# A fused graph kernel: in the edge pass of its third layer, products, copies and one register read are placed elsewhere, and ScalarE weights the one-hots

## The diff under test

Five things are changed in the edge pass with `edge_net`. The added products of `Soon` stand 7 tiles behind the point at which their rows are due, instead of 1, and the widening copies avoid the tiles at which the layernorm's ScalarE work stands. That layernorm is placed one sixteenth later. ScalarE copies the sums and applies the sigmoid ahead of its two DMA issues. The one-hots are weighted by four ScalarE multiplications with a scale per partition, right behind the sigmoid, instead of one VectorE multiplication. Each engine reads the slot of a block's rows once, ahead of the wait for the data.

```diff
@@ -67,6 +67,7 @@
 SOON_SLOTS = 8
 SOON_SHEETS = 3
 SOON_LAG = 8
+SOON_AFTER = 7
 FAR = 1e6
 LN_EPS = 1e-5
 L2_EPS = 1e-12
@@ -508,20 +509,25 @@
                 ready = [FIRST_GROUP[SOON_PARTS[q + 1] + 1] * GROUP for q in range(len(SOON_SIZES))]
                 end = TURNS * RING
                 self.pe_at, self.act_at, self.dve_at, self.clear_at = {}, {}, {}, {}
+                self.norm_at = {FIRST_GROUP[i] * GROUP + j for i in range(STEPS) for j in range(STEP_GROUPS[i] * GROUP)
+                                if (j + 1) * RING // (STEP_GROUPS[i] * GROUP) >= 14}
                 made_at = []
                 for q, n in enumerate(SOON_SIZES):
                     mine = [k for k, (u, _, _) in enumerate(self.pieces) if self.units[u][0] == q]
                     for m, k in enumerate(mine):
                         u, lo, _ = self.pieces[k]
-                        at = (min(ready[q] + 1 + m * (ready[q + 1] - ready[q]) // len(mine), end - 1)
+                        at = (min(ready[q] + SOON_AFTER + m * (ready[q + 1] - ready[q]) // len(mine), end - 1)
                               if q + 1 < len(SOON_SIZES) else end)
                         made_at.append(at)
                         self.pe_at.setdefault(at, []).append(k)
                         before = max(at - SOON_LAG, made_at[self.freed(k)] + 1 if u >= 2 else 0)
-                        before += before % GROUP == 0
+                        other = before
+                        while other % GROUP == 0 or other in self.norm_at:
+                            other += 1
+                        before = other if other <= at - 4 else before + (before % GROUP == 0)
                         self.act_at.setdefault(min(before, end), []).append(k)
                     if q >= 2:
-                        self.clear_at[ready[q - 1] + 5] = q
+                        self.clear_at[ready[q - 1] + SOON_AFTER + 3] = q
                 for n in range(len(self.units)):
                     late = made_at[self.last_piece[n]] + 3
                     late += late % GROUP == 3
@@ -836,14 +842,22 @@
                             g, q = divmod(k, GROUP)
                             if edge_net and q == 0:
 
-                                if g % 2 == 0:
-                                    load_rel(i + 1, g // 2)
-                                load_window(i + (g + 2) // GROUPS, (g + 2) % GROUPS)
                                 if i * GROUPS + g >= 1:
                                     copy_sums(i * GROUPS + g - 1)
                                 act.wait_ge(sem["dot_done"], i * GROUPS + (g + 1))
                                 nc.scalar.activation(weight[:, g % 2, :], dot[:, g % 2, :], ACT.Sigmoid,
                                                      bias=b2).then_inc(sem["weight_done"], 1)
+                                act.wait_ge(tiles_done, i * RING + GROUP * (g + 3))
+                                act.wait_ge(onehot_ready, i * 2 + (g // 2 + 1))
+                                act.wait_ge(sem["weight_done"], i * GROUPS + (g + 1))
+                                j = g * GROUP % HALF
+                                for q in range(GROUP):
+                                    last = nc.scalar.mul(onehot_w[:, g % 2, q, :], onehot[:, g // 2, j + q, :],
+                                                         weight[:, g % 2, q:q + 1])
+                                last.then_inc(sem["weighted"], 1)
+                                if g % 2 == 0:
+                                    load_rel(i + 1, g // 2)
+                                load_window(i + (g + 2) // GROUPS, (g + 2) % GROUPS)
 
                         if loop == "edges":
                             if edge_net:
@@ -887,6 +901,8 @@
 
                             n = i * (2 * GROUPS) + 2 * g
                             k = g * GROUP
+                            if n:
+                                dve.wait_ge(sem["dot_done"], i * GROUPS + g)
                             dve.wait_ge(sem["z_done"], i * GROUPS + (g + 1))
                             nc.vector.tensor_tensor(hidden[:, :, :], zt[:, g % 2, :, :], ring[:, k:k + GROUP, 0:D],
                                                     ALU.subtract).then_inc(sem["net_own"], 1)
@@ -901,14 +917,6 @@
 
                         def tile(i, k, ahead=True):
                             g, q = divmod(k, GROUP)
-                            if edge_net and q == 0:
-
-                                dve.wait_ge(sem["weight_done"], i * GROUPS + (g + 1))
-                                dve.wait_ge(tiles_done, i * RING + GROUP * (g + 3))
-                                j = g * GROUP % HALF
-                                nc.vector.tensor_tensor(onehot_w[:, g % 2, :, :], onehot[:, g // 2, j:j + GROUP, :],
-                                                        weight[:, g % 2, :].unsqueeze(2).to_broadcast([P, GROUP, WIN]),
-                                                        ALU.mult).then_inc(sem["weighted"], 1)
                             if q == 0 and g % 2 == 0:
 
                                 one_hots(i + g // 2, 1 - g // 2)
@@ -2044,14 +2052,13 @@
             def __init__(self, w4, b4):
                 self.w4, self.b4 = w4, b4
 
-            def slot_of(self, eng, i, c):
-
+            def slot_of(self, eng, i):
 
                 if not self.in_pass:
-                    return self.rows[0][:, 0, c, :]
+                    return [self.rows[0][:, 0, c, :] for c in range(2)]
                 q = group_of_part(i)
                 slot = eng.value_load(soon_slot[0:1, i + 1:i + 2], min_val=0, max_val=SOON_SLOTS - 1)
-                return self.rows[q % 2][:, bass.ds(slot, 1), c, :].rearrange("p o d -> p (o d)")
+                return [self.rows[q % 2][:, bass.ds(slot, 1), c, :].rearrange("p o d -> p (o d)") for c in range(2)]
 
             def buffers(self, tmp):
                 s = {n: tmp.enter_context(sbuf(n, [P, w])) for n, w in
@@ -2080,12 +2087,13 @@
                 m.apart()
                 nc.scalar.copy(acc[:, 0, blk], zeros[:, :])
                 m.done("cleared", nc.scalar.copy(acc[0:1, 1, blk], zeros[0:1, :]))
-                yield 13
-                yield from self.norm_act(m, s["x"][:, :], s["st"], s["h2"][:, :], 14)
+                yield 14
+                yield from self.norm_act(m, s["x"][:, :], s["st"], s["h2"][:, :], 15)
+                high, _ = self.slot_of(act, i)
                 m.need(self.act, "h_row")
                 if self.in_pass and i in SOON_PARTS:
                     act.wait_ge(self.sem["rows_clear"], group_of_part(i) + 1)
-                m.done("high", nc.scalar.copy(self.slot_of(act, i, 0), s["h2"][:, :]))
+                m.done("high", nc.scalar.copy(high, s["h2"][:, :]))
 
             def on_dve(self, dve, m, i, b, added):
                 s, p = self.b
@@ -2104,11 +2112,11 @@
                                                                scalar=node_deg[:, bass.ds(b, 1)], in1=s["u"][:, :],
                                                                op0=ALU.mult, op1=ALU.add), wait=True)
                 m.done("new_x", nc.vector.tensor_tensor(s["x"][:, :], s["x"][:, :], s["v"][:, :], ALU.add), wait=True)
-                yield from self.norm_dve(m, s["x"][:, :], s["st"], 13)
+                yield from self.norm_dve(m, s["x"][:, :], s["st"], 14)
+                high, low = self.slot_of(dve, i)
                 yield 15
                 m.need(self.act, "high")
-                m.done("low", nc.vector.tensor_tensor(self.slot_of(dve, i, 1), s["h2"][:, :],
-                                                      self.slot_of(dve, i, 0).bitcast(FP), ALU.subtract))
+                m.done("low", nc.vector.tensor_tensor(low, s["h2"][:, :], high.bitcast(FP), ALU.subtract))
 
             def on_pe(self, pe, m, i, b, added):
                 s, p = self.b
```

## The computation

```python
def _L2_gnn_ref(x, src, dst, W1, b1, W2, b2, W4, b4):
    theta = x[dst] - x[src]
    w = jax.nn.sigmoid(jax.nn.relu(theta @ W1 + b1) @ W2 + b2)
    w_theta = w * theta
    agg = jax.ops.segment_sum(w_theta, dst, num_segments=n_nodes)
    indeg = jax.ops.segment_sum(jnp.ones((dst.shape[0], 1), x.dtype), dst, num_segments=n_nodes)
    return agg + indeg * (x @ W4 + b4)
```

```python
    for i in range(NUM_LAYERS):
        agg = jax.ops.segment_sum(x[src], dst, num_segments=N) / denom
        ...
```

## Where the time went without the edit

| What | Value |
|---|---|
| Time, median of 3 runs | 6645.01 us |
| Profiled execution, its own time | 6639.79 us |
| Its span in the trace | 6638.0 us |
| Mean granted TensorE clock | 0.912 of full |
| PE, DVE, ACT, POOL busy in the span | 5921.8, 4109.4, 2771.1, 2524.6 us |
| First and last sigmoid of the edge pass (`weight`, L845) | at 4459.1 and 5730.8 us |

### Profiler output for the unedited kernel

One profiled execution on the slowest core, in us unless ns is written; L12 is line 12 of the kernel. 1 busy time (PEld: TensorE's weight loads), 2 busy tenths in 40 slices (PEclk: granted clock), 3 DMA queues, 4 the chain that ended last, 5 costly groups with the idle time before them and its releaser, 6 DMA issues. The chain is left out here.

```text
span 6638.0 us, 135673 instructions
## 1 busy us (share of the span) xinstructions
PE 5921.8 (89%) x44527; PEld 4671.8 (70%) x44527; DVE 4109.4 (62%) x11591; ACT 2771.1 (42%) x6865; POOL 2524.6 (38%) x2576
## 2 busy tenths in 40 slices
PE   3999986999999799999889999978888888669999
PEld 1555554777777688888778888856655566459998
DVE  6777754666666456566556666657677766445544
ACT  3555542344333233333234444433445445434444
POOL 0000000000000677777477777747666666100000
PEclk6999997999999899999999999985788878759999
DMA  5444436555553666666476666645666666327776
GB/s 143 138 127 133 122 112 213 192 178 174 177 181 109 194 187 186 185 186 187 126 219 189 191 191 190 192 135 151 186 189 194 191 190 196 110 81 242 244 263 224
DMA packets 749485, 1163.85 MB, mean 175 GB/s; under 512 B 248209, under 2 KB 574901, under 8 KB 746738
## 3 DMA queue, kind: packets, MB, share of 16 engines
q1 hardware_dynamic: 536674, 511.71, 24.9%
q0 software_dynamic: 147392, 438.33, 23.6%
q10 hardware_dynamic: 64720, 205.13, 9.2%
HBM read 982.50 MB, written 172.42 MB: 174 GB/s over the span
## 5 line engine op out<-in xcount | busy, mean ns | idle before, releaser
L805 POOL DMA_INDIRECT ring<-parts,src_idx x1664 | 1629.3, 979 | 650.1 <-issue 470.7
L805 POOL DMA_INDIRECT ring<-rows_yh,src_idx x832 | 827.9, 995 | 487.9 <-issue 227.4
L1454 PEld LDWEIGHTS hid<-agg,big 128*128 128x128 f32 x6272 | 740.0, 192 | 39.8 <-issue 35.2
L1454 PE MATMUL hid<-agg,big 128*128 128x128 f32 x6272 | 757.1, 276 | 0.0
L1345 ACT ACTIVATE strong<-hid,s_b 128x128 f32<-128x128 f32 x1568 | 446.5, 368 | 643.2 <-PE hid L1454 640.6
L2975 PE MATMUL agg_ps<-worked,halved 128*128 128x448 f32 x2688 | 573.3, 371 | 0.0
L2975 PEld LDWEIGHTS agg_ps<-worked,halved 128*128 128x128 f32 x2688 | 503.3, 190 | 41.2
L574 PE MATMUL soon_ps<-soon_worked,soon_rows 128*128 128x448 f32 x1344 | 448.3, 460 | 56.7 <-DVE soon_rows L2110 30.7
L928 DVE TENSOR_TENSOR acc<-acc,sums 128x128 f32 x416 | 120.3, 289 | 582.9 <-PE sums L959 461.5
L959 PEld LDWEIGHTS sums<-onehot,ring 128*128 128x128 bf16 x9984 | 357.1, 99 | 155.4 <-issue 82.0
L959 PE MATMUL sums<-onehot,ring 128*128 128x64 bf16 x9984 | 379.0, 194 | 81.0 <-DMA ring<-parts,src_idx 78.5
(11 more groups left out here) (477 smaller groups left out, 12034.9 us busy)
## 6 DMA issues: line engine op xcount, KB each, us to landing
acc<-adj SPq DMA_DIRECT2D x294, 784.0 KB, 9.7
rows_ring<-halves SPq DMA_DIRECT2D x98, 896.0 KB, 6.6
soon_staged<-adj ACTq DMA_DIRECT2D x84, 784.0 KB
adj<-big ACTq DMA_DIRECT2D x7, 5488.0 KB
adj<-acc ACTq DMA_DIRECT2D x7, 5488.0 KB
relb<-rel_rows ACTq DMA_DIRECT2D x106, 256.0 KB
ring<-parts,src_idx POOLq DMA_INDIRECT x1664
parts<-cut SPq DMA_DIRECT2D x98, 192.0 KB, 1.9
```

Of the source, the lines that this page charges most:

```text
L805: nc.gpsimd.indirect_dma_start(ring[:, k, 0:YH] if edge_net else ring[:, k, :], None, table, bass.IndirectOffsetOnAxis(ap=src_idx[:, i * R ...
L1454: ins = nc.tensor.matmul(p["hid"][:, bank_at, j * P:(j + 1) * P], w["s1"][:, k, e, j * P:(j + 1) * P], s["agg"][:, k, :], start=(k == 0), ...
```

## On the chip

Run time went up by 0.95%.

The changed kernel took 6701.21 us (median of 6 runs, 6683.0 to 6717.64), the kernel before 6641.99 us (median of 6, 6622.44 to 6651.68). The ratio is 1.0095, 95% interval [1.0078, 1.0113]: it is slower by some 63 us by this ratio (59 us between the medians). The profiled execution has a span of 6702.1 us against 6638.0 us. From the first to the last sigmoid (`weight`) the pass takes 1331.5 us (4454.4 to 5785.9) instead of 1271.7 us: 60 of the 64 us lie in the edge pass. Ahead of it the changed kernel takes 5 us less, and behind it 9 us more. Part of the 9 us is work that left the pass: 132 matmuls of the added products (`soon_ps`) run behind the last sigmoid, where 108 did before.

What follows compares the result with a forecast made beforehand. TensorE was taken to bound the 1277 us edge pass, 1091 us busy, with about 186 us idle to win. Terms 28 + 39 + 10 - 22 gave 55 us won, hence 6590 us, range 6530 to 6665.

Steps and rivals of the forecast that it cites:

- gains of 77 us: Edge pass: 28 us from added products, 39 us from copying sums first, 10 us from VectorE's relief and shorter waits.
- The charge of 22 us: ScalarE in the edge pass: most multiplications fit its waits, but later weighted one-hots, copies and widening cost 22 us.
- The price of one multiplication: ScalarE weighting: each multiplication between 0.30 us (128x4) and 0.49 us (128x128), 1.2 to 2.0 us per group.
- the 250 to 410 us of the forecast: ScalarE over 208 groups: added work from the multiplications, on top of its 605 us of busy time.
- the 39 us: Transposes waiting 78.6 us for ScalarE's copied sums: copying ahead of two DMA issues wins about half, 39 us.
- 28 us: Added products on TensorE: longer lag removes most of 7 waits for rows, 30.7 us in all; 28 us won.
- a share of 10 us: VectorE: 87 us weighting, 72 us waiting for weights, most of 62 us before low rows; mostly off-path, 10 us won.
- VectorE's relief: VectorE loses 87 us of weighting; mostly off TensorE's path, counted within the 10 us term.
- The clock, which the forecast set aside: TensorE in the edge pass: about 186 us idle is all a new order can win, "apart from the clock", mean 0.77.
- The rival: ScalarE paces groups: 0.8 us more to weighted one-hots in half of 208 groups, 83 us; 6690 us. Slower over 0.3%: 0.16.

## Looking back

### Why the prediction was wrong

**The forecast.** It said 6590 us, faster by 55 us: gains of 77 us, less 22 us charged for ScalarE. The kernel became slower by 63 us (ratio 1.0095), so the direction was wrong. Two steps failed, each by some 60 us. The charge of 22 us for ScalarE's four multiplications was too small: they cost 78 us. And the gains were waiting time counted as time: everything but the weighting gained 15 us together (with the weighting back on VectorE and all else as changed, the kernel took 6623 us, ratio 0.9977 with an interval of [0.9961, 0.9993], which is 5 to 26 us). Either error alone would have left a kernel about as fast as before (15 - 22 = -7 us, 77 - 78 = -1 us); it takes both to make 63 us.

**The main cause: ScalarE's time.** Weighting on ScalarE takes four multiplications of 0.33 us in each of the 208 groups; ScalarE's busy time in the edge pass rose from 605 to 828 us. With the weighting back on VectorE and all else as changed, the kernel took 6623 us instead of 6701 us: the weighting costs 78 us. That it is the time on ScalarE, and not the later one-hots, was shown with VectorE weighting and four multiplications into an unused buffer on ScalarE: 6700 us. The prediction charged 22 us, on the ground that most of the work would fit into ScalarE's waits. It took idle time on an engine for free room. ScalarE works in the order of its program, and behind the sigmoid stand things that TensorE needs soon: the window for the hidden rows, the copy of the sums, the widened counts.

**The price of one multiplication was right, the total was not.** The price was bounded by 0.30 and 0.49 us and measured 0.333 us. The four take 1.06 us from first start to last end, since they overlap. So ScalarE got 223 us more of busy time, under the 250 to 410 us of the forecast, and this smaller load still cost more than three times the charge. The Trainium skill, "ScalarE: Activation LUTs", section "What ACT_TABLE_LOAD costs", gives 186 ns plus 0.833 ns per element plus 93 ns for a per-partition operand, which would be an estimate of 332 ns for 64 elements, and an overlap of 93 ns. The trace agrees: 333 ns, and (1.06 - 0.333) / 3 = 0.24 us from start to start.

**An order that the forecast counted only as a gain.** It credited 39 us for the copy of the sums in front of the two DMA issues. The wait for the copied sums did go, from 78.6 us to 0.8 us, more than forecast. But what stood in front now stands behind: the window loads come after the copy, the wait for the dot product, the sigmoid and the four multiplications, and TensorE's wait for windows rose from 20 to 113 us. With VectorE weighting, the new order alone made no measurable difference (6623 us with the loads behind, 6622 us with them in front, ratios 0.9977 and 0.9985): that is what the 39 us were worth. With ScalarE weighting it cost 42 us (ratio 1.0095 with the loads behind, 1.0031 with them in front). The two parts of the change interact, and the pair costs more than both alone: 0.46% for the weighting with the loads in front, 1.18% with them behind.

**The added products.** The 7 waits for rows, 30.7 us in all, went as forecast, and so did VectorE's 61.6 us of idle time ahead of the low part, with the read of the slot placed earlier. Yet the longer lag, the later norm and the slot reads alone gave 6622 us, 0.9985 of before with an interval of [0.9968, 1.0003]: 10 us, and 21 us at the best end of the interval, against 28 us and a share of 10 us forecast. Two things took the rest. The lag moved 24 matmuls of the added products behind the pass, where the kernel takes 914 us instead of 907. And in that kernel's traced pass TensorE had 38 us less of idle time and 35 us more of busy time, at a mean clock of 0.74 instead of 0.77. That execution was its slowest of ten; over all ten the whole program's clock averages 0.910 against 0.912 before, so the direction holds and the size is smaller. A term in waiting time was taken for a term in time.

**VectorE's relief.** Taking the weighting off VectorE (87 us of work) bought nothing that shows: where VectorE weights and ScalarE does as much spare work, the kernel takes 6655 us against 6657 us for ScalarE weighting, both with the loads in front. A gain from the relief could only be hidden by an equal loss from the later one-hots. The forecast had put it mostly off the path.

**The clock, which the forecast set aside.** TensorE's idle time in the pass fell from 186 to 172 us, while its busy time rose from 1091 to 1165 us. The granted clock has two levels here, 0.50 (1.2 GHz) and 1.00 (2.4 GHz). In a cut of 1140 us into windows of 4 us, the kernel before had TensorE idle for 12% of its time at full clock and 9% at half clock; the changed kernel 21% and 7%. It spent 536 us at half clock against 384 us before, at 4.6 TensorE instructions per us instead of 6.1 to 6.7. After a wait of 3.16 us for a window that ended at 4989.8 us, it ran at half clock until about 5004 us. The Trainium skill, "TensorE: Matmul & The Clock Gate", section "What's actually happening", says that the half rate is the default and that activity releases it; the stretch at 4990 us, idle first and slow after, agrees. An estimate of what the half clock costs is 152 us times (1 - 4.59 / 6.66), 47 us of the 60 us by which the traced passes differ. It is no proof that the clock is the cause. With lag, norm and slot reads alone there were 88 us more at half clock than before, 27 us by the same estimate, and the traced pass was 2 us shorter. And with nothing but the weighting moved to ScalarE in the kernel before (6667 us, ratio 1.0048), the traced pass was 27 us longer at an unchanged clock of 0.77, with 24 us more of idle time. ScalarE's time can show as waiting or as slow running; in the changed kernel it shows as slow running.

**The rival came true in kind.** The prediction named as the way to the other side that ScalarE paces the groups, 6690 us. It gave as the link the time from dot product to weighted one-hot; that link added nothing measurable to the time on ScalarE. What stays open is how much of the 78 us went through each piece of displaced ScalarE work. The position of the loads accounts for 42 us, and the trace names the windows; copies and widening were not taken apart. It is also open why late windows cost nothing without the multiplications: TensorE then waits 85 us for them, and 113 us with the multiplications, although these put the issue of a window only 0.5 us later behind the sigmoid.

### What to carry to other kernels

Idle time of an engine that works in program order is no free room for new work as long as something behind the new work is wanted soon. Before moving work there, list what stands behind it in that engine's order, and above all the DMA issues; an experiment with spare work into an unused buffer tells the cost before anything is moved.

When a load is moved behind other work, ask what it now waits for as well. A move that is harmless by itself can be the costly half of a pair: measure the two edits in all four combinations.

Where TensorE alternates between its two clock levels, a wait removed need not be time won. Count busy time and granted clock beside the waits, compare the sum, and check that the profiled execution lies near the median.

When work is given a longer lag, count what the lag pushes past the end of the loop.

### What was not expected of the hardware

Two kernels with the same matmuls, and with less idle time on TensorE in the slower one's edge pass: 172 us idle and 1165 us busy at a clock of 0.71, against 186 us idle and 1091 us busy at 0.77.

A window load that was issued at 4984.53 us, 1.2 us behind a load of 256 KB of targets, held TensorE until 4989.83 us, 5.3 us later, with the DMA engines busy for 0.93 of the time between 4986 and 4990 us. Between the issue of a window and the first matmul that reads it lay 7.4 us in the kernel before (median) and 4.2 us in the changed one, 4.4 us with the weighting back on VectorE. With a delay of that size, moving the loads behind the sigmoid is enough to make windows late.

DMA issues placed behind four ScalarE multiplications did not wait for all of them. The window loads went out 0.5 us later behind the sigmoid than without the multiplications, which take 1.06 us.
